# The last six layer norms of an attention and expert kernel: from VectorE to ScalarE and GpSimd

**Trace summary.** One profiled execution on the slowest core, in us unless ns is written; L12 is line 12 of the kernel. 1 busy time (PEld: TensorE's weight loads), 2 busy tenths in 40 slices (PEclk: granted clock), 3 DMA queues, 4 the chain that ended last, 5 costly groups with the idle time before them and its releaser, 6 DMA issues. The chain is left out here.

```text
span 1197.7 us, 33719 instructions
## 1 busy us (share of the span) xinstructions
PE 993.9 (83%) x10838; PEld 708.2 (59%) x10961; DVE 856.0 (71%) x2718; ACT 699.3 (58%) x1452; POOL 533.5 (45%) x548
## 2 busy tenths in 40 slices
PE   2878888888888888876878773999999999999960
PEld 0434555555455555543444542799999999988850
DVE  5678888788888888789878443855555555799736
ACT  1166777767777777764666571555555555555530
POOL 1133444434443444432788883366653333354322
PEclk9989999999999999997999875999999999999985
DMA  3922332233222332231341641122221111344224
GB/s 103 363 77 88 99 90 67 80 93 108 68 70 91 99 95 68 74 91 54 85 116 61 197 125 40 44 72 70 72 59 48 49 45 50 98 137 128 75 71 123
DMA packets 103326, 109.08 MB, mean 91 GB/s; under 512 B 15440, under 2 KB 84304, under 8 KB 103216
## 3 DMA queue, kind: packets, MB, share of 16 engines
q1 hardware_dynamic: 93616, 88.86, 25.2%
q0 software_dynamic: 8640, 17.97, 4.6%
q10 hardware_dynamic: 960, 0.79, 0.2%
HBM read 58.25 MB, written 44.33 MB: 86 GB/s over the span
## 5 line engine op out<-in xcount | busy, mean ns | idle before, releaser
L596 POOL TENSOR_SCALAR_AFFINE_SELECT probs<-probs 128x1024 f32<-128x1024 f32 x128 | 140.2, 1096 | 284.6 <-ACT probs L816 284.4
L816 ACT ACTIVATE probs<-t_bank 128x512 f32<-128x512 f32 x256 | 153.1, 598 | 171.1 <-PE t_bank L673 140.1
L923 DVE TENSOR_REDUCE partial_max<-s_bank 128x4 f32<-128x512 f32 x256 | 176.2, 688 | 96.1 <-PE s_bank L679 94.1
L1293 POOL DMA_INDIRECT y_rows<-y_out,y_row x142 | 138.7, 976 | 195.5 <-ACT y_out L1416 188.0
L673 PE MATMUL t_bank<-arena 51*128 51x128 bf16 (+2 forms) x1792 | 209.2, 245 | 3.5 <-ACT probs L816 1.9
L735 PE MATMUL c_bank<-probs,v_aug 128*32 128x128 f32 (+2 forms) x3584 | 187.0, 335 | 0.4 <-ACT probs L823 0.4
L927 DVE TENSOR_REDUCE partial_max<-s_bank 128x4 f32<-128x512 f32 x256 | 174.3, 681 | 0.0
L1467 PEld LDWEIGHTS y_bank<-arena,h_t 128*128 128x128 f32 x1136 | 148.0, 191 | 17.6 <-issue 5.5
L679 PE MATMUL s_bank<-arena 48*128 48x128 bf16 x1024 | 105.1, 225 | 58.3 <-DVE partial_max L923 38.1
L1416 ACT ACTIVATE y_out<-y_bank,y_weight 128x128 f32<-128x128 f32 x142 | 52.3, 368 | 173.2 <-PE y_bank L1467 169.3
L819 ACT ACTIVATE probs<-t_bank 128x512 f32<-128x512 f32 x256 | 152.7, 596 | 0.0
(11 more groups left out here) (168 smaller groups left out, 1853.4 us busy)
## 6 DMA issues: line engine op xcount, KB each, us to landing
parts<-part SPq DMA_DIRECT2D x96, 128.0 KB, 2.4
arena<-parts SPq DMA_DIRECT2D x128, 96.0 KB
x_in<-x_slots SPq DMA_DIRECT2D x142, 66.0 KB
x_slots<-probs SPq DMA_DIRECT2D x16, 528.0 KB, 6.4
arena<-parts SPq DMA_DIRECT2D x128, 64.0 KB
picks<-y_rows SPq DMA_DIRECT2D x32, 256.0 KB, 3.2
x_t<-in_x_t SPq DMA_DIRECT2D x16, 256.0 KB, 3.1
arena<-parts SPq DMA_DIRECT2D x128, 32.0 KB
```

The source lines that it names most:

```text
L596: pool.affine_select(out=blocks, in_=blocks, compare_op=ALU.is_ge, fill=0.0, base=0, pattern=[[0, PAIR * NT], [1, P]], channel_multiplier= ...
L816: act.activation(diagonal, t_bank[0][:], ACT.Exp, scale=SCALE).then_inc(t_taken[0], 1)
L923: nc.vector.tensor_reduce(partial_max[:, half, at, DIAG_CELL::CELLS], s_bank[0][:].rearrange("p (n c) -> p n c", n=NT), AX.X, ALU.max).the ...
L1293: pool.indirect_dma_start(out=y_rows, out_offset=bass.IndirectOffsetOnAxis(ap=y_row[:, t.block(-3):t.block(-3) + 1], axis=0), in_=y_out[t. ...
```

**Old kernel.**

| what | value |
|---|---|
| median of 3 executions | 1204.85 us (1198.28 to 1205.38) |
| profiled execution | 1199.39 us, span 1197.7 us |
| busy: TensorE / VectorE | 993.9 us (83%) / 856.0 us (71%) |
| busy: ScalarE / GpSimd | 699.3 us (58%) / 533.5 us (45%) |
| last scatter issued by GpSimd | at 1159.39 us |
| last group final | at 1190.5 us |

**Reference program.**

```python
x = _layernorm(x + attention(x))
probs = softmax(x @ gate_w + gate_b)
top_w, top_idx = top_k(probs, 2)              # weights scaled to the sum 1
h = silu(einsum('td,edf->tef', x, w1)) * einsum('td,edf->tef', x, w3)
out_e = einsum('tef,efd->ted', h, w2)
x = _layernorm(x + einsum('ted,te->td', out_e, combine))

def _layernorm(x, eps=1e-05):
    m, v = mean(x), var(x)
    return (x - m) / sqrt(v + eps)
```

**Change tried.** ScalarE computes `final = total_sum * rstd + shift` for the last six groups with one activation per tile, where VectorE computed `(total_sum - mean) * rstd`. GpSimd makes `shift = -mean * rstd` in two small multiplications. VectorE no longer normalises in the tail, but waits before group g for group g-2 to be final. GpSimd has one `drain` behind its last scatter, and one more constant is set at the start.

```diff
+            pool.memset(minus_one[:], -1.0).then_inc(made, 1)
+            pool.wait_ge(made, 3)
...
+            def negate_mean(g):
+                p = g % 2
+                pool.wait_ge(mean_made, CG * (g + 1))
+                if g > tail[1]:
+                    pool.wait_ge(final_made, CG * (g - 1))
+                pool.tensor_tensor(shift[p][:], mean_var[p][:, :, 0], minus_one[:], ALU.mult).then_inc(mean_negated, 1)
+
+            def make_shift(g):
+                p, n = g % 2, g - tail[0] + 1
+                pool.wait_ge(mean_negated, n)
+                pool.wait_ge(rstd_made, g + 1)
+                pool.tensor_tensor(shift[p][:], shift[p][:], rstd[p][:], ALU.mult).then_inc(shift_made, 1)
...
+            pool.drain()
             for g in tail:
+                negate_mean(g)
                 scale(g)
+                make_shift(g)
...
             for g in tail:
+                if g > tail[1]:
+                    dve.wait_ge(final_made, CG * (g - 1))
                 add_up(g // 2, g % 2)
                 moments(g // 2, g % 2)
-                if g > tail[0]:
-                    normalise((g - 1) // 2, (g - 1) % 2, True)
-            normalise(tail[-1] // 2, tail[-1] % 2, True)
...
             steps(act, n_blocks, first_block[1], body)
+            for g in tail:
+                p, n = g % 2, g - tail[0] + 1
+                act.wait_ge(summed, g + 1)
+                act.wait_ge(shift_made, n)
+                act.wait_ge(final_made, CG * g)
+                act.wait_ge(stored[p], 16 * (g // 2))
+                for i in range(CG):
+                    act.activation(final[p][:, i, :], total_sum[p][:, i, :], ACT.Identity, scale=rstd[p][:, i:i + 1],
+                                   bias=shift[p][:, i:i + 1]).then_inc(final_made, 1)
```

More of the change, by code:

```diff
@@ L1157, in experts @@
     rstd = [sb(f"rstd2{p}", [P, CG]) for p in range(2)]
+    minus_one = sb("minus_one2", [P, CG])
+    shift = [sb(f"shift2{p}", [P, CG]) for p in range(2)]
     final = [sb(f"final{p}", [P, CG, D]) for p in range(2)]
@@ L1194, in experts @@
     rstd_made = sem("rstd_made2")
+    mean_negated = sem("mean_negated2")
+    shift_made = sem("shift_made2")
     final_made = sem("final_made")
@@ L1279, in _ @@
             pool.memset(minus_half[:], -0.5).then_inc(made, 1)
-            pool.wait_ge(made, 2)
+            pool.memset(minus_one[:], -1.0).then_inc(made, 1)
+            pool.wait_ge(made, 3)
             pool.affine_select(out=ident[:], in_=ident[:], compare_op=ALU.not_equal, fill=1.0, base=0,
@@ L1436, in _ @@
             steps(act, n_blocks, first_block[1], body)
+            for g in tail:
[7 more added lines that the diff above has]
+                                   bias=shift[p][:, i:i + 1]).then_inc(final_made, 1)
         @block.tensor
         def _(pe):
-            pe.wait_ge(made, 3)
+            pe.wait_ge(made, 4)
             pe.wait_ge(routing.offsets_made, 1)
```

**Predicted.** Behind the last scatter, VectorE (one group per 2.9 us) and transfers (4.6 us from group g final to g+3) bound the tail; group 15 ends at 1188.8 instead of 1190.5, gaining 1.7 us. With the earlier times' spread: 1202 us, 1196 to 1206.

**After the run.** Change in run time: -0.61%.

The changed kernel takes 1196.21 us in the median of 13 executions (1193.32 to 1203.29), the kernel before 1206.77 us in 13 beside it. The ratio is 0.9939, with a 95% interval of 0.9915 to 0.9963: 0.6% faster. It is the ratio of the means, 1197.5 and 1204.8 us. The medians lie further apart, since the executions of either kernel gather at two times: of the kernel before three took 1198.3 to 1199.7 us and ten 1204.9 to 1207.7, of the changed one nine took 1193.3 to 1198.2 and four 1200.6 to 1203.3. The profiled execution took 1201.58 us (span 1199.7), more than the 1199.39 us (span 1197.7) of the one profiled before. The whole spans can't be compared, since the two had moved apart before the changed code begins. The exit of the attention stage, whose code is the same in both, shows it.

What follows compares the result with a forecast made beforehand.

Steps and rivals of the forecast that it cites:

- the sum: Behind the last scatter: schedule of groups 10 to 15 by two rules, group 15 final at 1188.8 instead of 1190.5 us.
- The drain falls into the 8 us for which GpSimd has nothing to do.: Behind the last scatter: the new GpSimd drain fits the 8 us idle before the first variance.
- Strongest way to the other side: Tail: ScalarE loads a table, starts cold or pays nearer 0.5 us an activation; with a costly drain on top, 1207 us.
- A group is final some 6.1 us after its first addition starts: Last six groups: each group's own chain takes some 6.1 us, where group 15 before needs 5.2.
- group 15 final 1.7 us sooner: End of the last six groups: final at 1188.8 instead of 1190.5 us, 1.7 of the expected 6.6 us.
- The four activations: ScalarE's normalising per group: 0.41 us each as in the attention, 1.7 for four against 1.1 on VectorE.
- The transfers set the pace: Tail from the third group on: group g+3 begins no sooner than 4.6 us after group g is final.
- The spread of the times before, 7 us: Whole kernel: the three times before lie 7 us apart, more than the change moves.

**Why the prediction was right in its range and wrong in its reasons.**

It forecast 1202 us (1196 to 1206) and a change within 1%, with a gain of 1.7 us, all of it from the last six groups. The measured median is 1196.21 us and the ratio 0.9939 (0.9915 to 0.9963). The change is within 1%, and the median lies 0.2 us inside a range whose width came from the scatter of the executions. That the range held is luck as far as the sum goes: the gain behind the last scatter is 5.1 us, three times the forecast, and 4.4 of it lies behind the last group, where the prediction expected nothing to change.

**The main cause: GpSimd's drain at the exit of the block.** The exit of the block has a drain instruction for every engine, and the kernel ends only behind the last of them. In the kernel before, GpSimd's drain took until 8.1 us behind its last power, to 1197.5 us, while the last group was final at 1190.5 and its store had landed by 1193.1. The kernel's end waited for that drain for over 4 us. The changed kernel pays the same drain (9.26 us from its issue, 8.1 behind the scatter ahead of it) right behind the last scatter, while GpSimd waits for the first variance anyway, and the one at the exit takes 0.3 us. From the last group's end to the end of the span it went from 7.2 to 2.8 us, 4.4 of the 5.1 us. With the drain alone, VectorE still normalising, the stretch from the last scatter to the end fell from 38.3 to 34.3 us; with the move to ScalarE alone it fell to 36.9, and with both to 33.2 and, in a second execution, 33.0.

**Point by point:**

- *"The drain falls into the 8 us for which GpSimd has nothing to do."* Right as to its cost, and only half of the matter. The drain ended at 1175.5 us and GpSimd's first work of the six groups began at 1175.60, 0.32 us behind the operation that made its operand, where it is 0.08 in the other five groups; group 10 took 6.6 us so, and 6.5 with ScalarE normalising and no drain. The prediction asked what the drain adds and not what it takes away. The sum stopped at the last group's end, 1190.5 us, and carried the 7.2 us from there to the end of the span over unchanged. A store that lands 2.4 us behind the last normalising can't fill 7.2 us: that gap was on the profile's page, and was the sign of something else at the end.
- *"Strongest way to the other side: ... a costly drain on top, 1207 us."* The drain was costly, 8 us, and this is why it helped. It would have cost time only where something waits for GpSimd: with the drain one scatter earlier, that scatter came 7.3 us late, while the stretch behind it took 33.0 us as in the changed kernel.
- *"A group is final some 6.1 us after its first addition starts"; group 15 final 1.7 us sooner.* The mechanism was right, the size was off: groups took 6.0 to 6.6 us, and the gain from the first addition to the last group's end was 0.7 us (25.0 to 24.3), and 1.0 (to 24.0) in three other executions with ScalarE normalising. Groups 10, 13 and 15 set the end, one behind the other. They took 6.6, 6.4 and 6.2 us, and group 13 began 5.0 us behind the end of group 10; the sum had 6.4, 6.1 and 6.1 us, and 4.6. The four activations are as forecast (1.65 us against 1.7). What the sum left out behind group 10 is GpSimd beside VectorE's next addition: the power of group 13 took 1.40 us, started while an addition of VectorE ran, and 1.01 otherwise, and the negation of group 10 took 0.53 instead of 0.20. In the kernel before, the power of group 10 had taken 1.41 us in the same way. The Trainium skill, "GPSIMD Engine Reference", section "Key points", says that GpSimd shares its SBUF interfaces with VectorE and contends with VectorE's instructions of two SBUF inputs. The additions are such instructions, and the trace agrees.
- *"The transfers set the pace": group g+3 begins 4.6 us behind group g.* Partly. Group 13 began 5.0 us behind the end of group 10 in the changed kernel and 4.7 to 4.8 in three other executions with ScalarE normalising. It waited for its fetch: the profile names ScalarE, but group 11 was final at 1181.72 us, before VectorE was free at 1182.12, and in the second execution of the changed kernel the fetch landed at 1176.17 and the addition began at 1176.27. Ahead of groups 12 and 15 it was ScalarE's normalising that VectorE waited for, through the new wait for group g-2. So the 6.6 us taken off VectorE's work bought 0.7 to 1.0 us.
- *The spread of the times before, 7 us, is wider than what the change moves.* Right, and it hides in which execution one looks at. The attention stage, with the same code, ended between 739.2 and 747.2 us in five executions (two of the changed kernel, one each of the kernel before, of the drain alone and of the move alone). Both ends of that range are the changed kernel's own. From there to the last scatter the five took 419.1 to 420.3 us. The ratio of 0.9939 is 7 us and a second comparison of the same two kernels gave 0.9967 (0.9937 to 0.9996), 4 us. The 5.1 us of the traces lie between.

**What to carry to other kernels.**

Look at the stretch from the last store's landing to the end of the span, and at which engine's drain ends last there. If it is GpSimd's behind a stage full of indirect transfers, drain it once behind its last transfer, where it has nothing to do for as long as the drain takes (8 us here) and nothing waits for it; the drain at the exit is then short. Compare the stretch around the change and not whole spans, where the stage ahead varies by more than the change moves.

**What the runs showed of the hardware.**

- A drain of GpSimd is not free behind indirect transfers. It took 8.1 us behind 182 of them, 7.3 behind 88, 4.1 behind 50, 2.6 behind 31 and 1.5 behind 2, counted from the end of the operation ahead. At the exit of the kernel before it took 8.1 us although the last transfer had been issued 29 us earlier and had landed before the six groups were fetched, so it isn't the wait for the landing. A drain with one transfer or none since the one before ended 0.1 to 0.2 us behind the operation ahead. The number of transfers decides and not the time since the last drain: 67 us and 47 transfers gave 3.9 us, 137 us and 50 transfers 4.1. Why it costs this stays open.
- The Trainium skill, "VectorE: DVE Perf Modes", section "The DRAIN you can't avoid", tells of drains from the preamble and postamble of about 12 ns on all engines. That figure doesn't carry over to the drains at the exit of a kernel's own block: in the kernel before they lasted 7 ns on SyncE, 397 on ScalarE, 805 on TensorE, 1,151 on VectorE and 9,166 on GpSimd. All but SyncE's were issued while the last operation of their engine still ran.
- GpSimd's small operations stretch when they start while an addition of VectorE is under way: in the changed kernel a power on 128x4 from 1.01 to 1.40 us, a multiplication from 0.20 to 0.30, 0.47 and 0.53 us. Each of these three multiplications ended 0.06 us behind the addition in which it had started. One that started 0.04 us ahead of an addition (group 13's negation) took its 0.20 us.
